# First attention: value products between the two pairs of heads of a step

**Profiler page.** The page is one execution under the profiler, slowest core; times in us unless marked ns, Lnnn a source line. Parts: engine busy times, 40 slices in busy tenths (PEclk is TensorE's granted clock), DMA queues, the critical chain, the costliest instruction groups (busy, mean ns, idle before and its releaser), DMA issues. The chain is left out here.

```text
span 3300.8 us, 60992 instructions
## 1 busy us (share of the span) xinstructions
PE 2153.2 (65%) x20240; PEld 1315.2 (40%) x20240; DVE 1544.2 (47%) x4980; ACT 1125.5 (34%) x2175; POOL 1159.5 (35%) x1060
## 2 busy tenths in 40 slices
PE   2678888888887888622137777736989953258860
PEld 1123333333333333211126666624767633247750
DVE  4566666666666676355211111134656536433432
ACT  0255555555555555400013333313333310013320
POOL 0433433333343343145621111145666404501117
PEclk6688888888888898855568888867888865579985
DMA  2322222222222222112134444421111112145545
GB/s 41 132 87 93 97 93 94 93 97 89 89 88 89 89 93 79 46 53 66 43 90 124 131 137 125 131 68 39 49 46 48 26 47 71 47 117 163 167 120 146
DMA packets 351521, 292.50 MB, mean 89 GB/s; under 512 B 78620, under 2 KB 317884, under 8 KB 345020
## 3 DMA queue, kind: packets, MB, share of 16 engines
q1 hardware_dynamic: 313148, 243.05, 24.7%
q0 software_dynamic: 18688, 41.98, 3.9%
q10 hardware_dynamic: 19456, 4.46, 0.6%
HBM read 192.51 MB, written 94.77 MB: 87 GB/s over the span
## 5 line engine op out<-in xcount | busy, mean ns | idle before, releaser
L711 DVE CUSTOM_DVE_ANT_0 sd<-pmax,late 128x512 f32<-128x512 f32 x1024 | 658.3, 685 | 344.9 <-PE pmax L467 344.9
L620 ACT ACTIVATE pt<-psco 128x512 f32<-128x512 f32 x1024 | 554.9, 596 | 447.5 <-PE psco L493 437.6
L822 POOL TENSOR_TENSOR sdc<-sd,cmax 128x512 f32<-128x512 f32 x256 | 266.1, 1040 | 694.5 <-DVE cmax L711 694.2
L467 PE MATMUL pmax<-stack_k,stack_q 48*128 48x512 bf16 x1024 | 312.7, 418 | 211.8 <-DMA stack_k<-bouncek 173.1
L1491 POOL DMA_DIRECT2D ys<-e_ysb x112 | 80.0, 714 | 719.3 <-DVE e_ysb L1458 622.1
L503 PE MATMUL pot<-pt,vx 128*16 128x512 f32 x2048 | 299.0, 658 | 8.5 <-ACT oTs L626 8.0
L1361 PE MATMUL e_phid<-e_xT,e_w1s 128*128 128x256 f32 x896 | 284.5, 448 | 4.2 <-DVE e_xT L1443 2.2
L467 PEld LDWEIGHTS pmax<-stack_k,stack_q 48*128 48x128 bf16 x1024 | 73.7, 94 | 445.0 <-DMA stack_k<-bouncek 178.1
L1375 PEld LDWEIGHTS e_py<-e_w2s,e_act_out 128*128 128x128 f32 x1792 | 235.8, 205 | 9.1
L493 PE MATMUL psco<-ident,sdc 128*128 128x128 f32 x1024 | 238.0, 316 | 0.0
L1352 PE MATMUL e_pT<-e_ident,e_xt 128*128 128x128 f32 x224 | 48.3, 300 | 288.7 <-DMA e_b2s<-L_ffn_b 288.7
(11 more groups left out here) (240 smaller groups left out, 3447.7 us busy)
## 6 DMA issues: line engine op xcount, KB each, us to landing
e_w2s<-L_ffn_w SPq DMA_DIRECT2D x112, 256.0 KB
stack_q<-bounceq SPq DMA_DIRECT2D x64, 384.0 KB
stack_k<-bouncek SPq DMA_DIRECT2D x64, 384.0 KB
e_w1s<-L_ffn_w SPq DMA_DIRECT2D x40, 512.0 KB
e_w1s<-L_ffn_w SPq DMA_DIRECT2D x72, 256.0 KB
e_xt<-xs SPq DMA_DIRECT2D x112, 128.0 KB
ys<-e_ysb POOLq DMA_DIRECT2D x112, 128.0 KB, 3.5
bounceq<-partsq SPq DMA_DIRECT2D x32, 384.0 KB, 3.1
```

What stands on the lines that cost most here:

```text
L467: nc.tensor.matmul(out[:], stack_q[b % 2][o:o + KMAX, 0, i, c * P:(c + 1) * P], stack_k[b % 2][o:o + KMAX, 0, i, :], start=True, stop=True ...
L620: nc.scalar.activation(pt[g % 2][:, j, :], src[:], ACT.Exp).then_inc(sco_free, 1)
L711: nc.vector.tensor_tensor_reduce(out=sd[g % 2][:, place(j), :], in0=src[:], in1=late[:, o:o + S], scale=1.0, scalar=LOWEST, op0=ALU.mult, ...
L822: nc.gpsimd.tensor_tensor(sdc[:, g % NSD], sd[g % 2][:, :, c * P:(c + 1) * P], cmax[:, u % 2, c, :].unsqueeze(2).to_broadcast([P, 4, P]), ...
```

**Timings so far.**

| before | |
|---|---|
| median of 3 runs | 3308.18 us |
| the profiled execution | 3302.66 us, span 3300.8 us |
| TensorE busy, 300 to 600 / 600 to 900 / 900 to 1200 us | 247.36 / 249.29 / 251.14 us |
| granted TensorE clock in these | 0.86 / 0.89 / 0.91 |
| VectorE busy in these | 191.38 / 197.09 / 199.52 us |
| ScalarE busy in these | 163.42 / 166.53 / 170.69 us |
| TensorE idle before the score matmuls for maxima (L467), whole span | 211.8 us, of which 173.1 us ended by the DMA that loads stack_k |
| VectorE idle before the row maxima (L711), whole span | 344.9 us, ended by those matmuls |
| ScalarE idle before the exponentials (L620), whole span | 447.5 us, 437.6 us ended by the scores (L493) |

**Task.**

```python
latent_kv = (k + v) @ W_down_kv
k_rec = (latent_kv @ W_up_k).reshape(b, s, H, HD).transpose(0, 2, 1, 3)
v_rec = (latent_kv @ W_up_v).reshape(b, s, H, HD).transpose(0, 2, 1, 3)
scores = jnp.einsum('bhqd,bhkd->bhqk', qh, k_rec) / math.sqrt(d)
decay = jnp.exp(-LAMBDA_DECAY * jnp.abs(t[:, None] - t[None, :]))
attn = jax.nn.softmax(scores * decay[None, None, :, :], axis=-1)
out = jnp.einsum('bhqk,bhkd->bhqd', attn, v_rec)
```

**Change tried.** In `weigh`'s caller on TensorE the products of the preceding step are issued behind the first pair's scores instead of behind the second pair's. ScalarE's, VectorE's and GpSimd's programs and all waits keep their form.

```diff
                     for i in range(2):
                         if m < NG:
                             score_for_max(m, 2 * i)
                             score_for_max(m, 2 * i + 1)
                         scores(g, i)
-                    if g > 0:
-                        weigh(g - 1)
+                        if i == 0 and g > 0:
+                            weigh(g - 1)
                     for name, n in extras(b, f):
                         does[name](n)
                 weigh(NG - 1)
```

**After the run.** Run time went up by 2.6%.

The changed kernel takes 3382.67 us (median of 4 runs, 3378.25 to 3390.68), against 3295.09 us for the kernel before in the same comparison: a ratio of 1.0261, 95% interval 1.0182 to 1.034, so 2.6% slower. The profiled execution has a span of 3382.9 us against 3300.8 us.

What follows compares the result with a forecast made beforehand. TensorE was taken to set the pace in the first attention. Cost 2.95 us less gain 1.74 us gave net +1.2 us per batch, about +19 us over 16: 3322 us, range 3288 to 3355.

Steps and rivals of the forecast that it cites:

- The wait at the openings: First attention, one step in four: value products opening a unit need pot emptied by ScalarE's copy; TensorE idles from 704.50-start pair's time until 706.22.
- Its price: Per opening, 0.86 us more at full clock, 1.48 us at the lower; three openings cost 2.95 us per batch.
- the old level, near 0.9: First attention: granted clock near 0.9, so a fifth of the time at the lower level.
- the strongest way to a slower kernel: New idle spots lower the granted clock for a tenth more of 160 exposed steps: some 3362 us; slower by over 1%, 0.28.
- the 2.2 us: Estimated extra time of each exposed step at the lower clock, where a pair with products behind it takes far longer.
- The gain: Second pair of a step spared its stall for a free pmax buffer: 0.31 us less per step, 1.74 us per batch.
- the next step's first pair mostly shielded: Behind the moved products, the extras between steps mostly shield the following first pair from a stall; no size given.
- The load does swallow what happens under it: Steps 2 to 7 of each batch end in the stack wait, some 11 us, which swallows their gain or loss.

**Why the prediction was wrong.**

The prediction was no change beyond 1%, 3322 us; the kernel took 3382.67 us, 2.6% more than before. **The main cause is that the value products which open a unit now come up on TensorE before ScalarE has copied the old unit out of pot, the one PSUM buffer in which they add up, so that TensorE idles 1.66 us in each of 63 units, 104.6 us in all (8.0 us before).** With ScalarE's copy made one step earlier, and TensorE's order left as changed, that wait disappears and the kernel takes 3238.75 us, 1.35% faster than before (3289.68 us in that comparison). With only the products that open a unit put back behind both pairs, the wait falls to 6.5 us and the time to 3295.28 us. With the copy made late in the old order instead, the same wait (103.9 us) takes the old kernel to 3402.93 us. The wait, not the order, makes the change slow. The batch means below are taken from the end of TensorE's wait for a batch's stacked keys and queries, the stack wait, to the issue of the load that ends the next one: ten steps, three of which open a unit.

- *The wait at the openings was foreseen, with its cause and its length.* The prediction had the opening products wait for the copy to oTs, about 1.7 us behind the first pair of heads; 1.66 us were measured.
- *Its price was set too low; this is the step that failed.* The prediction took 0.86 us per opening at full clock, the time of the second pair that now follows instead of filling the gap, and 2.95 us per batch for three openings; the two pairs of kernels below measure 8.0 and 7.6 us. A step that kept the full clock, one under a load, rose from 3.83 to 4.91 us, 1.08 us more. The larger part of the error is the clock: the prediction took the old level, near 0.9, and so one fifth of the time at the lower level. In the ten steps the granted clock fell from 0.88 to 0.84. With levels of 1 and one half that is 2 x 0.12 x 49.83 = 12 us per batch at the lower level before and 2 x 0.16 x 54.23 = 17 us after. Products just behind the wait took 1.91 instead of 1.05 us. The prediction named a lower clock as the strongest way to a slower kernel, at 3362 us, and gave slower by over 1% a chance of 0.28. Its two sums start from different times: 3322 is the profiled 3302.66 plus 19, while 3362 comes out of the median, 3308.18 plus 19 and 16 x 2.2; from 3322 it would be 3357. It gives no working for the 2.2 us.
- *What a wait of this kind costs in all* can be read from two pairs of kernels. The changed kernel against the one with the copy a step earlier, the same order on TensorE: 4.70 us more idle and 3.33 us more busy per batch. The kernel before against the one with the late copy, again the same order: 4.46 us more idle and 3.09 us more busy. With three openings in that stretch, an opening costs about 1.5 us of idle time and 1.1 us of slower matmuls, 2.6 us; the prediction reckoned about 1 us with its clock. The lower clock accounts for the slower matmuls: busy time times granted clock, as an estimate of the work in full-clock us, is 39.8 us with the wait and 40.6 us without in the first pair of kernels, 40.8 and 41.6 us in the second.
- *The gain was misjudged both ways.* The change was to spare the second pair of a step its stall for a free pmax buffer (those from which VectorE takes the row maxima), 0.31 us in each step that opens no unit. At full clock the step ahead of that opening went from 3.60 to 3.45 us and the one behind it from 4.50 to 4.38 us, 0.12 to 0.15 us less. The prediction had the next step's first pair mostly shielded by the small pieces of other work between two steps; where little of that stands, the stall moves there (0.71 us for two score matmuls that take 0.39 us without it) rather than vanishing. But once the wait is gone the whole gain is some 51 us (3289.68 to 3238.75 us), more than the 28 us in 16 batches that the prediction had; the granted clock of 0.92 in those steps is a part of that, by the working above 7 us per batch at the lower level against 12. How much of the 51 us is due to the order and how much to the earlier copy was not measured apart.
- *The load does swallow what happens under it.* The prediction left out the steps that end in the stack wait. From the issue of a load to the end of the wait for it a batch takes 28.96 us before, 29.40 us after and 28.46 us with the early copy, and the loss of the changed kernel lies almost wholly in the other ten steps: 4.40 of 4.84 us per batch. This step held.

What stays open is why the clock falls. It falls with the waits in the old order (0.81) as well as in the new (0.84), and comes back when the wait is removed (0.92). But when the wait was filled with seven superfluous score matmuls, TensorE stood idle only 2.86 us in the ten steps, against 2.56 us in the kernel before, and still the granted clock was 0.81 and the kernel took 3404.93 us. The two prices of the wait are therefore shown together, by removing it and by adding it, and not apart. On this the Trainium skill, page "TensorE: Matmul & The Clock Gate", section "A second HAM failure mode: psum-queue depth-cycling", tells of a kernel in which frequent short idle times between groups of matmuls made the clock swing between its two levels. This trace agrees as to the swing (products of 1.05 and of 1.91 us in the same program); the run with the wait filled speaks against the amount of idle time alone deciding it.

**What to carry to other kernels.**

When an instruction moves earlier in an engine's queue, list every semaphore that it waits on and find when each is raised at the new place: an engine that works in order holds everything behind such a wait, here a pair of score matmuls that needed nothing of it, held for 1.66 us in each unit. A wait may be moved from the other end. Here the copy was put one step earlier, right behind the products that it reads, which had moved earlier too, and that turned 2.6% slower into 1.35% faster. The Trainium skill, page "Perfetto Trace Analysis", section "Optimization Strategy", has the general form: find the gap on the limiting engine, see which semaphore ended it, and make that dependency start sooner. The gap of the changed kernel measured 104.6 us and was ended by the copy.

When a wait is added on the engine that sets the pace, do not charge only its idle time: in this kernel about 0.7 us of slower matmuls came with each 1 us of it.

**What the runs showed of the hardware that was not expected.**

TensorE executed the same 20240 matmuls in the changed kernel and in the one whose copy to oTs is a step earlier, in the same order, and was busy 2164.2 and 2083.7 us: removing waits of 1.66 us made the work itself shorter. Matmuls put into the waits did not bring that back: the seven score matmuls took 1.68 us in 39 openings and 3.16 or 3.17 us in 14, and the granted clock between two loads was 0.81 with TensorE idle 2.86 us, where the kernel before had 0.88 with 2.56 us.
